# First edge layer on single buckets, attention layer with 24 of 25 buckets split

## The edit

The first layer gets a function of its own, `weighted_layer`, which works on single buckets. Two buckets of a tile (6, 18) are scaled whole by ScalarE and two (12, 23) whole by VectorE; for the other 21 ScalarE writes `first` and VectorE `second`, both from `edge_rows` in PSUM, which has five slots of one bucket. GpSimd only copies the weights and takes the root there. In `edge_layer`, now used for the attention layer alone, the whole units go from five buckets of a tile to one. Unchanged parts and those that answer to the old function are cut.

```diff
--- before.py
+++ after.py
@@ -1142,6 +1142,292 @@
+HALF = [12, 13]
+START = [0, 12]
+LAG = 5
+WHOLE0 = ((6, 18), (12, 23))
+def weighted_layer(nc, m, d):
...
+        SLOTS = 5
+        BY_SCALAR, BY_VECTOR = WHOLE0
+        scale = [sb(f"scale{h}", [128, 13, 1]) for h in range(2)]
+        first = [sb(f"first{i}", [128, F], F32R) for i in range(10)]
+        second = [sb(f"second{i}", [128, F], F32R) for i in range(10)]
+        whole = {i: sb(f"whole{i}", [128, F]) for i in BY_SCALAR + BY_VECTOR}
+        sums = [ctx.enter_context(nc.psum_tensor(f"sums_0_{i}", [P, 512], F32)) for i in range(2)]
+        edge_rows = [ctx.enter_context(nc.psum_tensor(f"edge_rows_0_{i}", [128, 512], F32)) for i in range(SLOTS)]
...
+        fin_at = dict(zip([6, 8, 9, 11, 14], range(fin.parts - 1))) | {18: fin.parts - 1}
...
+        def spot(slot, i):
+            return (5 * slot + i) % 10
...
+            def copy_weights(t, half):
+                i, n = START[half], HALF[half]
+                wait_part(pool, seconds, BY_SCALAR, t, i + n - 1 - TILES)
+                pool.sem_inc(may_copy, 1)
+                wait_part(pool, firsts, BY_VECTOR, t, i + n - 1 - TILES)
+                pool.tensor_copy(scale[half][:, 0:n, 0], m["table"][:, at(t), i:i + n].rearrange("p o n -> p (o n)")
+                                 ).then_inc(weights, 1)
+            def tile(t, slot, last, more):
+                copy_weights(t, 0)
+                copy_weights(t, 1)
+                if last is not None:
+                    fin.root(pool, last)
...
+            def edges_onehot(t, half, piece):
+                k, start, stop = [(0, 0, HALF[half]), (1, 0, 7), (1, 7, HALF[half])][piece]
+                n = HALF[half]
+                vec.wait_ge(rows_in[half], 32 * t + 32)
+                if k == 0:
+                    vec.wait_ge(turned, 4 * t + (CREDIT - 2 + 2 * half))
+                    into = from_source[half]
+                else:
+                    vec.wait_ge(gathered, TILES * t + (32 - TILES + START[half] + n))
+                    into = from_target[half]
+                edges = slice(start * RANKS, stop * RANKS)
+                vec.tensor_scalar(into[:, edges], rows[k, half][:, edges], m["row"][0:P, :], None, ALU.is_equal
+                                  ).then_inc(edges_hot, 1)
+            def second_part(t, i, slot):
+                half, b = half_of(i)
+                rows_of = edge_rows[i % SLOTS][:, 0:F]
+                if i in BY_VECTOR:
+                    vec.wait_ge(summed, TILES * t + (33 + i - TILES))
+                    vec.wait_ge(gathered, number(t, i))
+                    vec.tensor_scalar(whole[i][:, :], rows_of, scale[half][:, b, :], None, ALU.mult
+                                      ).then_inc(seconds, 1)
+                else:
+                    wait_part(vec, firsts, BY_VECTOR, t, i)
+                    vec.scalar_tensor_tensor(second[spot(slot, i)][:, :], rows_of, scale[half][:, b, :],
+                                             first[spot(slot, i)][:, :].bitcast(F32), ALU.mult, ALU.subtract
+                                             ).then_inc(seconds, 1)
+            def tile(t, slot, last, more):
+                for i in range(TILES):
+                    half, b = half_of(i)
+                    nxt = following(t, half) if more or half == 0 else None
+                    if b == 0:
+                        vec.wait_ge(weights, CREDIT + 2 * t + half + 1)
+                    if i not in BY_SCALAR:
+                        second_part(t, i, slot)
+                    if nxt and b in (0, 1, 3):
+                        edges_onehot(*nxt, {0: 0, 1: 1, 3: 2}[b])
+                    if last is not None and i in fin_at:
+                        if fin_at[i] == 0:
+                            vec.wait_ge(summed, number(last, TILES - 1))
+                        fin.part(vec, fin_at[i], last, 1 - slot, F)
...
+            def keep_turned(t, half, group):
+                i, n = turns[half][group]
+                i += START[half]
+                act.wait_ge(turned, 4 * t + (CREDIT + 2 * half + group + 1))
+                act.wait_ge(summed, TILES * t + (32 - TILES + i + n))
+                act.copy(to_nodes[:, i:i + n, :], turn[:, 0:n, 0:P]).then_inc(nodes_hot, 1)
+            def first_part(t, i, slot):
+                half, b = half_of(i)
+                act.wait_ge(summed, TILES * t + (33 + i - 10))
+                act.wait_ge(gathered, number(t, i))
+                into = whole[i] if i in BY_SCALAR else first[spot(slot, i)]
+                act.activation(into[:, :], edge_rows[i % SLOTS][:, 0:F], ACT.Copy, scale=scale[half][:, b, :]
+                               ).then_inc(firsts, 1)
+            def tile(t, slot, last, more):
+                for i in range(TILES):
+                    half, b = half_of(i)
+                    nxt = following(t, half) if more or half == 0 else None
+                    if b == 0:
+                        act.wait_ge(weights, CREDIT + 2 * t + half + 1)
+                    if i not in BY_VECTOR:
+                        first_part(t, i, slot)
+                    if nxt and b in (4, 8):
+                        keep_turned(*nxt, 0 if b == 4 else 1)
...
+            def gather(t, i):
+                half, b = half_of(i)
+                if b in (0, 7):
+                    pe.wait_ge(edges_hot, CREDIT + 6 * t + 3 * half + (2 if b == 0 else 3))
+                if (i - SLOTS) % TILES in BY_SCALAR:
+                    wait_part(pe, firsts, BY_VECTOR, t, i - SLOTS)
+                else:
+                    wait_part(pe, seconds, BY_SCALAR, t, i - SLOTS)
+                for part in range(2):
+                    last = pe.matmul(edge_rows[i % SLOTS][:, 0:F], from_target[half][:, b * RANKS:(b + 1) * RANKS],
+                                     m["hs"][:, part, i, :].rearrange("p (h e) -> p h e", e=HX)[:, :, 0:HD],
+                                     start=part == 0, stop=part == 1)
+                last.then_inc(gathered, 1)
+            def add(t, i, slot):
+                half, b = half_of(i)
+                pe.wait_ge(nodes_hot, 4 * t + (CREDIT + 2 * half + (b >= turns[half][1][0]) + 1))
+                if i == 0:
+                    pe.wait_ge(fin.sums_used, CREDIT + t - 1)
+                if i in BY_SCALAR:
+                    wait_part(pe, firsts, BY_VECTOR, t, i)
+                else:
+                    wait_part(pe, seconds, BY_SCALAR, t, i)
+                if i in whole:
+                    last = pe.matmul(sums[slot][:, 0:F], to_nodes[:, i, :].bitcast(F32), whole[i][:, :], start=i == 0,
+                                     stop=i == TILES - 1)
+                else:
+                    for n, message_part in enumerate((first, second)):
+                        last = pe.matmul(sums[slot][:, 0:F], to_nodes[:, i, :], message_part[spot(slot, i)][:, :],
+                                         start=i == 0 and n == 0, stop=i == TILES - 1 and n == 1)
+                last.then_inc(summed, 1)
+            def tile(t, slot, last, more):
+                for i in range(TILES):
+                    half, b = half_of(i)
+                    nxt = following(t, half) if more or half == 0 else None
+                    gather(t, i)
+                    if i >= LAG:
+                        add(t, i - LAG, slot)
+                    elif last is not None:
+                        add(last, TILES + i - LAG, 1 - slot)
+                    if nxt and b in (4, 8):
+                        turn_sources(*nxt, 0 if b == 4 else 1)
...
@@ -1224,7 +1510,7 @@
         turns = [(0, 6), (6, 7)]
-        WHOLE = [(2, 7, 12), (0, 4, 9)]
+        WHOLE = [(12,), (0,)]
         READ = [(4, 10), (2, 7)] if kind == 0 else [(), ()]
         POOLED = [tuple(u for u in range(PER) if u not in WHOLE[s] + READ[s]) for s in range(2)]
         by_vector = {0: POOLED, 1: [tuple(range(PER))] * 2}[kind]
@@ -1786,7 +2072,7 @@
         load_and_starts(nc, m, d)
         build_table(nc, m, d)
         project(nc, m, 0, 0, split=True)
-        edge_layer(nc, m, d, 0)
+        weighted_layer(nc, m, d)
         project(nc, m, 1, 1, split=True, attn=0)
         attention_inputs(nc, m)
         edge_layer(nc, m, d, 1)
```

More of the change, by code:

```diff
@@ L1142, in _, with sem, sb, part @@
             pool.nop()
+HALF = [12, 13]
[3 more added lines that the diff above has]
+def weighted_layer(nc, m, d):
+    with ExitStack() as ctx:
+        def sem(name):
+            return ctx.enter_context(nc.semaphore(f"{name}_0"))
+        def sb(name, shape, dt=F32):
+            return ctx.enter_context(nc.sbuf_tensor(f"{name}_0", shape, dt))
+        rows_in = [sem(f"rows_in{h}") for h in range(2)]
+        edges_hot = sem("edges_hot")
+        turned = sem("turned")
+        nodes_hot = sem("nodes_hot")
+        weights = sem("weights")
+        gathered = sem("gathered")
+        firsts = sem("firsts")
+        seconds = sem("seconds")
+        summed = sem("summed")
+        may_copy = sem("may_copy")
```

(111 more changed lines are left out.)

## What the kernel has to compute

```python
edge_index = jnp.stack([src, dst])
x = _layernorm(x + _L0_gnn_ref(x, src, dst, edge_weight, kernel, bias))   # first edge layer
x = _layernorm(x + _L1_gnn_ref(x, edge_index, W, a_l, a_r))               # attention layer
...
def _L0_gnn_ref(x, edge_row, edge_col, edge_vals, kernel, bias):
    h = x @ kernel
    agg = segment_sum(edge_vals[:, None] * h[edge_col], edge_row)
    return relu(agg + bias)
def _gat_forward(x, W, a_l, a_r, edge):
    h = (x @ W).reshape(n, 4, 64)
    e = leaky_relu(hl[row] + hr[col], 0.2)
    att = softmax of e over the edges of each row
    return segment_sum(att[:, :, None] * h[col], row)
```

## The kernel as it stood

| | before |
|---|---|
| median of 3 runs | 1927.68 us (1927.23 to 1930.22) |
| the profiled execution | 1927.81 us |
| its span | 1925.7 us |
| PE busy | 1474.0 us (77%) |
| DVE busy | 1347.8 us (70%) |
| ACT busy | 900.3 us (47%) |
| POOL busy | 809.7 us (42%) |
| index rows, one half of 13 buckets, one of 12 | 406.2 KB, 375.0 KB, each for sources and targets |

### Profiler output for the unedited kernel

How to read it: one execution, slowest core, us unless ns; L and a number is a source line. 1 busy time by engine, 2 the same in 40 slices (tenths; PEclk the granted TensorE clock), 3 DMA queues, 4 the chain that set the end, 5 groups by cost and what they waited for, 6 DMA issues and landing times. The chain is left out here.

```text
span 1925.7 us, 42294 instructions
## 1 busy us (share of the span) xinstructions
PE 1474.0 (77%) x12367; PEld 1316.0 (68%) x12367; DVE 1347.8 (70%) x2597; ACT 900.3 (47%) x1700; POOL 809.7 (42%) x776
## 2 busy tenths in 40 slices
PE   0089868888888887659999999986999989998000
PEld 0045457777777776448898889875999889997000
DVE  3299826767777775858888888865666577776355
ACT  0022245555655654437777777654444444444000
POOL 0200025656665665228878878763000000002284
PEclk9999998999999999869999999997999989999555
DMA  3100002222222220022222222200000000001222
GB/s 109 14 0 0 1 23 109 86 82 86 88 85 81 90 86 25 0 86 92 95 87 93 89 95 90 93 15 1 0 0 0 0 1 0 0 0 33 46 61 66
DMA packets 63469, 96.62 MB, mean 50 GB/s; under 512 B 25879, under 2 KB 37678, under 8 KB 63428
## 3 DMA queue, kind: packets, MB, share of 16 engines
q1 hardware_dynamic: 55028, 92.31, 13.5%
q0 software_dynamic: 4800, 3.59, 0.9%
q10 hardware_dynamic: 3600, 0.23, 0.1%
HBM read 89.25 MB, written 6.82 MB: 50 GB/s over the span
## 5 line engine op out<-in xcount | busy, mean ns | idle before, releaser
L1313 POOL TENSOR_TENSOR second<-message,first 128x520 fp32r<-128x520 f32 (+1 forms) x450 | 614.7, 1380 | 317.9 <-ACT first L1476 315.7
L1578 PE MATMUL edge_rows<-hs,from_target 125*128 125x256 f32 (+1 forms) x2500 | 456.9, 304 | 49.4 <-DVE second L1399 31.2
L1476 ACT CAST first<-message 128x520 fp32r<-128x520 f32 (+1 forms) x450 | 280.4, 624 | 303.9 <-DVE message L1388 187.0
L1578 PEld LDWEIGHTS edge_rows<-hs,from_target 125*128 125x128 f32 x2500 | 351.0, 191 | 82.0 <-DVE second L1399 39.4
L1085 PE MATMUL sums<-hs,kept 125*125 125x260 f32 x2500 | 387.4, 296 | 0.8 <-ACT kept L1111 0.8
L1085 PEld LDWEIGHTS sums<-hs,kept 125*125 125x125 f32 x2500 | 323.1, 188 | 1.1 <-issue 1.1
L1111 ACT CAST kept<-dense 125x500 fp32r<-125x500 f32 (+1 forms) x350 | 186.0, 532 | 233.2 <-PE dense L1074 233.2
L1034 DVE TENSOR_TENSOR arena<-ids,node_pairs 128x1000 bf16<-128x1000 bf16 (+1 forms) x300 | 215.4, 761 | 93.2 <-PE dense L1074 88.2
L1605 PE MATMUL sums<-first,to_nodes 128*125 128x256 f32 (+1 forms) x1000 | 262.7, 284 | 1.8 <-POOL second L1313 1.8
L1605 PE MATMUL sums<-second,to_nodes 128*125 128x256 f32 (+1 forms) x1000 | 260.3, 282 | 0.0
L1382 DVE TENSOR_TENSOR message<-edge_rows,scale 128x520 f32<-128x520 f32 (+1 forms) x325 | 215.4, 672 | 44.9 <-PE edge_rows L1578 41.3
(11 more groups left out here) (176 smaller groups left out, 1952.0 us busy)
## 6 DMA issues: line engine op xcount, KB each, us to landing
arena<-rows_dram SPq DMA_DIRECT2D x100, 406.2 KB
arena<-rows_dram SPq DMA_DIRECT2D x100, 375.0 KB
targets_dram<-hx SPq DMA_DIRECT2D x25, 127.0 KB
x_sb<-in_x SPq DMA_DIRECT2D x1, 3125.0 KB
out_dram<-x_sb SPq DMA_DIRECT2D x5, 625.0 KB
w_sb<-in_w SPq DMA_DIRECT2D x4, 256.0 KB
dst_w<-in_dst ACTq DMA_DIRECT2D x25, 9.0 KB, 1.7
src_w<-in_src SPq DMA_DIRECT2D x25, 9.0 KB, 1.7
```

Source lines behind the costliest of these rows:

```text
L1313: pool.tensor_tensor(second[:, p, 0:wide], message[:, p, 0:wide], first[:, p, 0:wide].bitcast(F32), ALU.subtract).then_inc(seconds, 1)
L1476: act.copy(first[:, p, 0:wide], message[:, p, 0:wide]).then_inc(firsts, 1)
L1578: last = pe.matmul(edge_rows[(PER * slot + u) % 2][:, k, 0:wide], from_target[half][:, (b + k) * RANKS:(b + k + 1) * RANKS], rhs, start=pa ...
```

## Forecast, written ahead of the run

VectorE was to pace the first layer at 16.6 us a tile (55 us gained) and GpSimd the attention layer at 17.7 us (3 us lost): 1927.7 - 55 + 3, about 1876 us, 8 times in 10 between 1850 and 1902.

## Timing with the edit

Run time went down by 3.3%.

The changed kernel takes 1863.49 us (median of 4 runs, 1863.1 to 1864.01) against 1927.45 us before, a ratio of 0.9666 (95% interval 0.965 to 0.9683): 64 us saved. The two parts of the change pull against each other. The timeline of the profiled execution gives each layer's stretch, from the start of VectorE's first one-hot to the start of the last normalization of the layer. The attention layer of before thus lies at 838 to 1286 us, and not at the 790 to 1220 us given further up.

What follows compares the result with a forecast made beforehand.

Steps and rivals of the forecast that it cites:

- two terms: Whole kernel: the first edge layer would gain 55 us and the attention layer would lose 3 us.
- one mechanism: Attention layer: the bound would pass from TensorE to GpSimd at nearly the same period, 17.7 us a tile.
- the forecast's price of 0.19 us a bucket: TensorE's saving for each bucket split: a whole bucket takes 0.43 us of issue, a split one 0.24.
- VectorE's work together with the allowance for waits: First layer: VectorE sets the pace with 15.9 us of work a tile; with waits the tile takes 16.6 us.
- Its 23 passes: First layer: VectorE's 23 bucket passes a tile at 0.44 us each, 10.1 us.
- the 0.7 us set aside for waits: First layer: waits at the pieces, bringing the tile from VectorE's 15.9 us of work to 16.6 us.
- That step: Attention layer: TensorE saves 0.76 us a tile, GpSimd's subtractions and root fill 17.2 us and become the bound, period 17.7 us.
- The way to a slower kernel: First layer stays at 18.9 us as VectorE returns slots late, attention tile stretches to 18.2 us: 1943 us; chance of slower 0.04.

Runs made afterwards that it cites:

- the first part alone: The changed kernel with its new first layer, but attention's old five whole buckets a tile put back: 1830.31 us, ratio 0.9498 to the kernel before.

## Afterwards

### Why the prediction was right, and where it was not

The time forecast was 1876 us with a range of 1850 to 1902; 1863.49 us was measured, so direction and range held. But two terms were off, in opposite directions, and one mechanism was wrong. The first layer gained 40 us more than forecast and the attention layer lost 28 us more; that the total came within 13 us is luck.

**The first layer gained more than forecast.** The forecast said that five single-bucket slots would let TensorE go on, that VectorE would then set the pace at 15.9 us of work, and that the tile would go from 18.9 to 16.6 us, 55 us in all (the two figures differ by 2.3 us, which is 57 us over 25 tiles; 2.2 was put). The layer gained 95.1 us, 19.07 to 15.26 us a tile with its start and end. This is the main cause of the measured outcome: with the new first layer alone the kernel took 1830.3 us, 97 us less than before. What in it does the work was also shown. With GpSimd's pass and the intermediate message dropped but the two double slots kept, the layer took 472.3 us against 476.7 us; with four single slots 409.1 us; with five 381.6 us. So the slots that come back one bucket at a time, and one more of them, are the gain; dropping GpSimd's pass gave 4 us by itself, which the kernel's time does not show clear of noise. The step from two double to four single slots also holds one bucket fewer in the whole form (about 5 us by the forecast's price of 0.19 us a bucket, an estimate) and another order of the sums, and single slots with GpSimd's pass kept were not tried.

The mis-sized term is VectorE's work together with the allowance for waits. In 360 us of the new first layer (300 to 660 us) there are 507 of VectorE's second passes, 21 a tile, so 24.1 tiles of 14.9 us. VectorE is busy 341.3 us of them, 14.1 us a tile, not 15.9. Its 23 passes were as forecast (227.2 us of second parts and 23.0 us of whole ones are 10.4 us a tile, forecast 10.1), and so were the one-hots (3.7 us, forecast 3.6). What was wrong was to add up the records. One runs into the next, as in these lines of the changed kernel (start, duration):

```profile
297.66 0.61 DVE L1276 TENSOR_SCALAR from_target<-arena,row 125x768 fp32r<-125x768 bf16 x1
...
298.19 1.26 DVE L1289 SCALAR_TENSOR_TENSOR second<-edge_rows,scale,first 128x256 fp32r<-128x256 f32 x3
```

The one-hot that starts at 297.66 us lasts 0.61 us, to 298.27, and the pass behind it starts at 298.19. Passes, one-hots and the layer's end (about 1.9 us) add up to 16.0 us a tile, in 14.1 us of busy time: about 2 us of them overlap. And the 0.7 us set aside for waits did not come. TensorE is busy 353.5 of 360 us, 14.6 us a tile where 14.2 us were forecast, and no wait for a slot stands in that window, at its matmuls or at its weight load: TensorE sets the pace, not VectorE, which keeps up.

**The attention layer lost 31 us, not 3.** The forecast said that TensorE would save 0.76 us a tile, that GpSimd's 12 subtractions and the root would fill 17.2 us, and that the bound would pass from TensorE to GpSimd at nearly the same period, 17.7 us. That step failed. GpSimd's own work was sized rightly (1382 ns an operation, 1389 forecast), but GpSimd never became the bound: it waited 39.8 us in 400 for ScalarE, no engine waited for it in that window, and with 11 subtractions, at 82% busy, the layer took 477.4 us, hardly less than the 478.9 us with 12. What GpSimd costs, it costs through VectorE. Two extra subtractions a tile on GpSimd, read by nobody, in the attention layer of before (behind the new first layer) lengthened it by 24 us, from 445.8 to 469.7 us, and again no engine waited for GpSimd. In the changed kernel, halving the columns of GpSimd's subtractions brought the layer from 478.9 to 419.1 us.

The durations show the way. Over the attention layer, VectorE's addition of x, with two inputs in SBUF, took 580 ns before the change, 1062 ns after it and 426 ns with the halved subtraction; its one-hot of 1664 elements 857, 1259 and 749 ns. The scaling of gathered rows, which reads PSUM, took 693, 693 and 696 ns: it does not notice GpSimd. Not every instruction of VectorE grew: the normalization, a tensor_scalar on SBUF, went from 1100 to 853 ns, the one-hots of 1536 elements hardly changed, and with 11 subtractions the one-hot of 1664 took 846 ns while the addition took 1063 ns. The two groups in the kernel after:

```profile
L1628 DVE TENSOR_SCALAR arena<-arena,row 125x1664 bf16<-125x1664 bf16 x22 | 27.7, 1259 | 0.0
...
L753 DVE TENSOR_TENSOR w_sb<-w_sb,x_sb 125x256 f32<-125x256 f32 x21 | 22.3, 1062 | 5.4 <-DVE w_sb L748 5.4
```

The Trainium skill, in "SBUF — State Buffer", section "Who interferes with whom", says that VectorE and GpSimd share a pair of SBUF ports, that an instruction of VectorE with two SBUF inputs contends with a GpSimd instruction that reads SBUF, that tensor_scalar can enter two-port modes, which contend too, and that an instruction with at most one SBUF input outside those modes does not. By that rule the addition suffers, so do the one-hots if they run in such a mode, and the scaling does not; the durations above agree.

What counts is where such an instruction stands. In the kernel after, the place of TensorE's longest wait, which comes back every second tile, reads as follows (timeline; start, duration, and in brackets the idle time before; the PE line of the sums is TensorE's last work ahead of its wait):

```profile
903.99 1.32 POOL L1599 TENSOR_TENSOR second<-message,first 128x520 fp32r<-128x520 f32 x1
904.26 1.33 DVE L753 TENSOR_TENSOR w_sb<-w_sb,x_sb 125x256 f32<-125x256 f32 x1 [0.26 <-DVE w_sb L748]
...
905.06 0.28 PE L1891 MATMUL sums<-second,to_nodes 128*125 128x260 f32 x1
905.51 0.69 DVE L1668 TENSOR_TENSOR message<-edge_rows,scale 128x520 f32<-128x520 f32 x1
906.12 1.06 DVE L1628 TENSOR_SCALAR arena<-arena,row 125x1664 bf16<-125x1664 bf16 x1
...
907.31 0.50 PE L1822 MATMUL turn<-identb,arena 125*128 125x125 bf16 x6 [1.97 <-DVE arena L1628]
```

The same place in the kernel before:

```profile
887.00 1.30 POOL L1313 TENSOR_TENSOR second<-message,first 128x520 fp32r<-128x520 f32 x1
...
887.30 1.04 PE L1605 MATMUL sums<-message,to_nodes 128*125 128x260 f32 x4
887.83 0.75 DVE L753 TENSOR_TENSOR w_sb<-w_sb,x_sb 125x256 f32<-125x256 f32 x1 [0.26 <-DVE w_sb L748]
...
889.11 1.08 DVE L1342 TENSOR_SCALAR arena<-arena,row 125x1664 bf16<-125x1664 bf16 x1
...
890.32 0.50 PE L1536 MATMUL turn<-identb,arena 125*128 125x125 bf16 x6 [1.03 <-DVE arena L1342]
```

TensorE, which needs the one-hot for the turning, stands for 1.97 us where it stood for 1.03. The one-hot itself takes as long as before here (1.06 and 1.08 us). The addition (L753) takes 1.33 us instead of 0.75 us, and what stands behind it on VectorE comes 0.58 us later. In both kernels it ends 0.28 us after the end of the GpSimd subtraction during which it began; the difference is that it began 0.83 us into the subtraction before and 0.27 us into it after. Where GpSimd was idle when it began, as at 870.90 us in the kernel before, it took 0.42 us; with the halved subtractions that was so nearly every time. The other 0.36 us of the longer wait is about what TensorE saves on its way there: a unit of two buckets, whole before (the four records at 887.30 us) and now split, which is 0.38 us at the forecast's 0.19 us a bucket, an estimate. That part of the saving only lengthens the wait. With the two idle subtractions, where the sums were those of before, the addition took 1.30 us and the wait 1.55 us, 0.54 and 0.52 us more than without them. A second wait of 0.91 us in every two tiles is new with twelve subtractions; the one-hot ahead of it took 1.46 us, and 0.64 us with ten.

Soon after the wait, the granted clock fell to half (1.2 GHz), as windows of one microsecond of the kernel after show, the clock being the third figure from the end:

```profile
906.00:907.00 1.00, 0.00 (x0) 0.00 (x0) 1.00 (x2) 0.62 (x1) 0.80 (x2) 1.00 0.33 132
...
910.00:911.00 1.00, 1.00 (x6) 1.00 (x6) 0.16 (x2) 0.89 (x2) 0.87 (x1) 0.50 0.31 126
```

The clock is back at 1.00 in the window from 912 us. This, too, comes back every second tile, and over 780 to 1180 us the mean is 0.95. A tile in the steady part went from 17.45 us (275 double scalings in 400 us, 12 a tile) to 18.8 us (255). Of that growth of about 1.35 us, by estimates from the views, TensorE's waits at the turning are +1.05 (11.5 us in 22.9 tiles before, 32.9 us in 21.25 after), its waits for slots +0.26, the clock about +0.9 (5% of 18.8), and the lighter sums -0.76: 1.5 us, near enough. The forecast put nothing for the first and the third: it had no term for longer instructions on VectorE or for a lower clock in attention.

**The way to a slower kernel** that was named, VectorE failing to return small slots, did not occur. Its other half, a stretched attention tile, did, by more than was put there: the layer grew by 1.26 us a tile against the 0.6 us in that case.

**Left open.** The eleventh subtraction brings the whole loss, the twelfth nothing more. The traces show part of the reason. At the place of the long wait the addition began 0.28 us into a subtraction with eleven and 0.27 us with twelve, and took 1.32 and 1.33 us, so the long wait is there with both. With eleven the second wait is missing (1.15 us a tile at the turning instead of 1.55), but two more buckets are whole, about 0.38 us a tile by the same price of 0.19 us a bucket. No run moved the addition against GpSimd's subtractions to test this. Nor was the clock's share measured apart: with the two idle subtractions 24 us were lost at a clock of 1.00 in the window, but without the gain from lighter sums.

### What to carry to other kernels

Where TensorE waits for buffers and no engine is full, look at how the buffers come back before looking at who does the work: moving a pass between engines gave 4 us here, not clear of noise, and cutting two double slots into single ones, with a fifth and one whole bucket fewer, gave 91 us. Before giving GpSimd more, list VectorE's instructions that run beside it by what they read. Those that read SBUF can grow, and by how much hung here on where in a GpSimd instruction they began: the addition took 0.42, 0.75 or 1.33 us. If TensorE waits behind one of them the cost is paid there, and no wait names GpSimd. Run the parts of a combined change apart: here the faster kernel was the first part alone, at 1830.3 us.

### What the runs showed of the hardware that was not expected

The granted clock of TensorE fell to 0.50, for about 3 us at a time and once for about 7 us, after waits of 2.0 us in an otherwise busy stretch (TensorE was busy 89% of 780 to 1180 us). In that window of the kernel after it fell behind each of the 11 waits of 1.95 to 1.98 us; with eleven subtractions behind 9 of 11 such waits; with the two idle subtractions behind one of 11 waits of 1.55 us; and in the kernel before behind none of 11 waits of 1.0 us. So the length of the wait alone did not decide it. The Trainium skill, in "TensorE: Matmul & The Clock Gate", section "HAM oscillation — how this bites in real kernels", tells of a matmul kernel whose clock drops again and again because TensorE stands idle between bursts; the trace agrees in kind; there the gaps come from DMA waits, and here from waits for VectorE.

VectorE's addition of two SBUF tiles took 0.42 to 0.43 us where GpSimd was idle when it began. Where it began during a GpSimd subtraction it ended 0.27 to 0.29 us after that subtraction's end, every time in the attention layers with ten, eleven and twelve subtractions and with the two idle ones. So it took 0.74 to 1.42 us, by how much of the subtraction was left.

A busy TensorE row can hide a wait: with four single slots in the first layer it was busy 98.4% of the window, with five 98.2%, and yet it did 7% fewer matmuls a us.
